# Scores of two slots at a time, and feed-forward parts shared out over pairs of rounds, in an attention and feed-forward layer

### What does this kernel compute?

```python
x = x + layernorm(attn(layernorm(x)))      # x: 32 x 2048 x 1024
x = x + layernorm(ffn(layernorm(x)))

def attn(h):                               # 16 heads of 64, window 512
    q, k, v = rope(h @ Wq.T + bq), rope(h @ Wk.T + bk), h @ Wv.T + bv
    # block of 512 queries against its own and the previous 512 keys
    p = softmax(where(band, q_blk @ k_ctx.T / 8, min))   # i <= j <= i + 512
    return (p @ v_ctx) @ Wo.T + bo

def ffn(h):
    prev = shift_by_one_row(h)
    xr, xk = mu_r * h + (1 - mu_r) * prev, mu_k * h + (1 - mu_k) * prev
    return sigmoid(xr @ W_r.T) * (square(relu(xk @ W_k.T)) @ W_v.T)
```

### What was edited?

Rounds are taken in pairs, and a pair is cut into as many beats as a round has slots. In a beat TensorE issues the scores of two slots one after the other and then a share of the 16, 14 or 12 parts of the pair; one attention group, if due, stands behind the first part. ScalarE takes the two exponentials first and then the evictions of the beat, with the `older` passes all in the first pair of rounds. VectorE does mixes 5 to 7 before the second mask of round 0 instead of behind it. The work itself stays the same.

```diff
--- before.py
+++ after.py
@@ -136,6 +136,19 @@
 
 
     SC0 = [8 * sum(len(slots_of(i)) for i in range(it)) for it in range(NIT + 1)]
+
+    def beats(it, rr):
+
+        ns = len(slots_of(it))
+        parts = [(r, i) for r in (2 * rr, 2 * rr + 1) for i in range(8 if r < 4 else 6)]
+        cut = [len(parts) * t // ns for t in range(ns + 1)]
+        return [(divmod(2 * ns * rr + 2 * t, ns), divmod(2 * ns * rr + 2 * t + 1, ns), parts[cut[t]:cut[t + 1]])
+                for t in range(ns)]
+
+    def attends_in(it, rr, t):
+
+        ns = len(slots_of(it))
+        return [(r, hd) for r in range(7) for hd in range(2) if ((r + 1) * ns - 1) // 2 + 1 + hd == ns * rr + t]
 
     def n_qk(it, p, wi, half):
         return 16 * it + 4 * p + 2 * wi + half + 1
@@ -659,44 +672,32 @@
         for it in range(NIT + 1):
             att, nxt, fin = has(it), has(it + 1), has(it - 1)
             b = it - 1
-            for r in range(8):
-                def fill(i):
-
-                    g, part = i // 2, i % 2
-                    if r == 0:
-                        if att:
-                            v_second(it, 4 + g, part)
-                    elif fin:
-                        if r < 3:
-                            k_group(b, 4 * r - 4 + g, part)
-                        elif r == 3:
-                            r_group(b, g, part)
-                        elif g == 0:
-                            r_group(b, r, part)
-                        elif g < 3:
-                            f_group(b, 2 * r - 9 + g, part)
-
-                ns = len(slots_of(it))
-                if att:
-                    scores(it, r, 0)
-                fill(0)
-                if att:
-                    scores(it, r, 1)
-                fill(1)
-                if att:
-                    scores(it, r, 2)
-                    if r > 0:
-                        attend(it, r - 1, 0)
-                fill(2)
-                if att and ns == 5:
-                    scores(it, r, 3)
-                fill(3)
-                if att:
-                    scores(it, r, ns - 1)
-                    if r > 0:
-                        attend(it, r - 1, 1)
-                for i in range(4, 8):
-                    fill(i)
+            def fill(r, i):
+
+                g, part = i // 2, i % 2
+                if r == 0:
+                    if att:
+                        v_second(it, 4 + g, part)
+                elif fin:
+                    if r < 3:
+                        k_group(b, 4 * r - 4 + g, part)
+                    elif r == 3:
+                        r_group(b, g, part)
+                    elif g == 0:
+                        r_group(b, r, part)
+                    elif g < 3:
+                        f_group(b, 2 * r - 9 + g, part)
+
+            for rr in range(4):
+                for t, (first, second, parts) in enumerate(beats(it, rr)):
+                    if att:
+                        scores(it, *first)
+                        scores(it, *second)
+                    for i, (r, part) in enumerate(parts):
+                        fill(r, part)
+                        if att and i == 0:
+                            for ar, hd in attends_in(it, rr, t):
+                                attend(it, ar, hd)
             if att:
                 attend(it, 7, 0)
             if nxt:
@@ -890,8 +891,8 @@
                     mask(it, r, 0)
                 if fin:
                     if r == 0:
-                        mix(b, 3)
-                        mix(b, 4)
+                        for m in range(3, 8):
+                            mix(b, m)
                     elif r == 1:
                         square(b, 0)
                     elif r == 2:
@@ -913,8 +914,8 @@
                     mask(it, r, 1)
                 if fin:
                     if r == 0:
-                        for m in range(5, 10):
-                            mix(b, m)
+                        mix(b, 8)
+                        mix(b, 9)
                     elif r == 1:
                         square(b, 1)
                         mix(b, 10)
@@ -1069,36 +1070,26 @@
                     elif i == 0:
                         tanh(b, r)
 
-            for r in range(8):
+            for rr in range(4):
                 ns = len(slots_of(it))
-                if att:
-                    exp(it, r, 0)
-                    exp(it, r, 1)
-                evict(r, 0)
-                if att:
-                    exp(it, r, 2)
-                if fin and r == 0:
-                    older(b, 4)
-                if att and ns == 5:
-                    exp(it, r, 3)
-                evict(r, 1)
-                if fin and r < 3:
-                    older(b, (5, 10, 14)[r])
-                if att:
-                    exp(it, r, ns - 1)
-                evict(r, 2)
-                if fin and r < 3:
-                    older(b, (6, 11, 15)[r])
-                evict(r, 3)
-                if fin and r == 0:
-                    older(b, 7)
-                    older(b, 8)
-                    older(b, 9)
-                elif fin and r == 1:
-                    older(b, 12)
-                    older(b, 13)
-                if fin and r > 4:
-                    norm_f(b, r - 5)
+                for t, (first, second, parts) in enumerate(beats(it, rr)):
+                    if att:
+                        exp(it, *first)
+                        exp(it, *second)
+                    if fin and rr == 0:
+                        older(b, 4 + 2 * t)
+                    for r, part in parts:
+                        if part % 2 == 1:
+                            evict(r, part // 2)
+                    if fin and rr == 0:
+                        older(b, 5 + 2 * t)
+                        if t == ns - 1:
+                            for m in range(6 + 2 * t, 16):
+                                older(b, m)
+                    if fin and rr > 1 and t == ns // 2 and 2 * rr > 4:
+                        norm_f(b, 2 * rr - 5)
+                    if fin and rr > 1 and t == ns - 1:
+                        norm_f(b, 2 * rr - 4)
             for g in range(4):
                 if nxt:
                     v_copy(it + 1, g)
```

### Where does the old version spend its time?

The page is one execution under the profiler, slowest core; times in us unless marked ns, Lnnn a source line. Parts: engine busy times, 40 slices in busy tenths (PEclk is TensorE's granted clock), DMA queues, the critical chain, the costliest instruction groups (busy, mean ns, idle before and its releaser), DMA issues.

```text
span 2322.5 us, 37664 instructions; the slowest of 8 cores (2293.6 to 2322.5 us)
## 1 busy us (share of the span) xinstructions
PE 2007.9 (86%) x13456; PEld 866.4 (37%) x13456; DVE 1587.8 (68%) x3082; ACT 1220.2 (53%) x1453; POOL 672.5 (29%) x740
## 2 busy tenths in 40 slices
PE   2625898999989899998989999898999999898947
PEld 0212343443434344343434334343443434343413
DVE  2423877776777767678687867667787777778554
ACT  2320673837455473746636383655726374664733
POOL 0322505042151504114050503215050412405021
PEclk9857999999999999999999999999999999999978
DMA  8896576656658665655756655674566655575331
GB/s 226 287 317 158 156 157 186 157 153 160 176 155 199 158 145 158 174 166 148 193 169 162 201 139 160 153 194 136 151 197 172 174 162 163 148 176 164 90 96 63
DMA packets 302754, 388.96 MB, mean 167 GB/s; under 512 B 215792, under 2 KB 215920, under 8 KB 298992
## 3 DMA queue, kind: packets, MB, share of 16 engines
q1 hardware_dynamic: 285296, 323.64, 52.7%
q10 hardware_dynamic: 17280, 62.92, 8.8%
HBM read 292.11 MB, written 44.04 MB: 145 GB/s over the span
## 4 chain that ended last, share of the span: by engine, by line
PE 57%; DMA 13%; POOL 9%; ACT 9%; DVE 6%; issue 3%; SPq 3%; ACTq 1%; POOLq 0%; DVEq 0%
PE pj L595 10%; PE pj L618 9%; PE pj L571 9%; DMA h2T<-ht 7%; PE av L550 7%; PE pj L639 6%; POOL yb L1178 5%; PE sB L532 3%; PE sA L532 3%; ACT oa L1041 3%; ACT P L985 3%; PE sA L504 2%; PE sA L470 2%; PE sB L470 2%; PE pj L488 2%
## 5 line engine op out<-in xcount | busy, mean ns | idle before, releaser
L985 ACT ACTIVATE P<-sB,small 128x1024 bf16<-128x1024 f32 (+1 forms) x304 | 324.6, 1068 | 143.5 <-PE sB L532 142.7
L1144 POOL TENSOR_TENSOR small<-small 128x1 f32<-128x1 f32 x128 | 81.5, 640 | 1096.9 <-DVE small L737 1096.9
L985 ACT ACTIVATE P<-sA,small 128x1024 bf16<-128x1024 f32 (+2 forms) x304 | 311.0, 1023 | 70.0 <-PE sA L532 62.7
L571 PE MATMUL pj<-xk,ring 128*128 128x512 bf16 x1024 | 263.8, 400 | 61.7 <-DVE xk L863 61.7
L595 PE MATMUL pj<-ring,xr 128*128 128x512 bf16 x1024 | 254.4, 380 | 4.8 <-DVE xr L863 4.2
L550 PE MATMUL av<-vx,P 128*128 128x65 bf16 x4480 | 184.8, 196 | 82.9 <-DVE P L814 82.0
L504 PE MATMUL sB<-hfm,ring 128*128 128x512 bf16 x960 | 223.7, 387 | 34.6 <-DVE P L788 34.6
L1012 ACT ACTIVATE yb<-yb,small 128x1024 f32<-128x1024 f32 x64 | 75.9, 1233 | 333.5 <-POOL small L1156 333.5
L618 PE MATMUL pj<-res,kact 128*128 128x512 bf16 x1024 | 249.5, 379 | 0.0
L504 PE MATMUL sA<-hfm,ring 128*128 128x512 bf16 x960 | 216.9, 379 | 26.1 <-DVE P L788 26.1
L1041 ACT ACTIVATE oa<-h2T,small 128x512 f32<-128x512 bf16 x256 | 174.3, 721 | 117.1 <-DMA h2T<-ht 116.2
(11 more groups left out here) (81 smaller groups left out, 2953.8 us busy)
## 6 DMA issues: line engine op xcount, KB each, us to landing
xs<-x SPq DMA_DIRECT2D x94, 512.0 KB, 4.9
ring<-wk_bf SPq DMA_DIRECT2D x64, 512.0 KB, 5.9
ring<-wr_bf SPq DMA_DIRECT2D x64, 512.0 KB, 5.3
out<-yb SPq DMA_DIRECT2D x64, 512.0 KB, 4.9
ring<-wk_bf ACTq DMA_DIRECT2D x60, 512.0 KB, 6.6
oa<-x SPq DMA_DIRECT2D x34, 512.0 KB, 7.8
ring<-wv_bf SPq DMA_DIRECT2D x30, 512.0 KB, 6.7
ring<-wq_bf SPq DMA_DIRECT2D x30, 512.0 KB, 7.1
```

What stands on the lines that cost most here:

```text
L571: m = e.matmul(pj[dk % 2][:, :], t[:, o:o + 128], xk[:, BS * ci:BS * (ci + 1)], start=ci == 0, stop=ci == 7)
L985: e.activation(out=view(buf, BS * s + qlo, [[2560, 2], [1, BS - qlo]]), in_=view(sS[i % 2], qlo, [[BS, 2], [1, BS - qlo]]), func=AF.Exp, s ...
```

### How fast was the old version?

| | before |
|---|---|
| time, median of 3 runs | 2317.29 us (2315.37 to 2317.3) |
| profiled execution, slowest core | 2322.5 us |
| TensorE busy | 2007.9 us (86%) |
| VectorE busy | 1587.8 us (68%) |
| ScalarE busy | 1220.2 us (53%) |
| GpSimd busy | 672.5 us (29%) |
| chain that ended last | TensorE 57%, DMA 13%, GpSimd 9%, ScalarE 9%, VectorE 6% |

### What was expected?

TensorE was taken to bound rounds 4 to 7 and ScalarE rounds 0 and 1. Terms of 1.6 + 1.5 + 1.0 = 4.1 us per block, less some tenths, in 15 passes gave about 55 us: 2262 us, range 2236 to 2300.

### Did it help?

Run time went down by 2.5%.

The changed kernel takes 2261.8 us (median of 4 runs, 2257.0 to 2458.6) against 2317.3 us: ratio 0.975, with a 95% interval of 0.9729 to 0.9771.

The account below looks back on a forecast made before the run.

Parts of the forecast that it names:

- Where the limits are: TensorE busy 34.30 of 34.30 us in rounds 4 to 7; ScalarE sets the pace in rounds 0 and 1, 19.31 of 22.00 us.
- The switch: Rounds 2 to 7: 2.5 fewer switches per round from scores to other work, 0.11 us each, 1.6 us a block.
- The mix brought forward: Before the first feed-forward matmul: one exponential and one eviction fewer bring its mix forward by 1.0 + 0.47 us.
- The wait in round 2: Start of round 2: TensorE's wait shrinks by 1 us or so, as later older passes finish by round 1's end.
- The clock: Rounds 0 and 1: a granted clock of 0.92 was read, but no term was given to it.
- Evictions behind two exponentials: In a TensorE beat of about 3.4 us, exponentials (2.00 us), a 0.6 us eviction and the next scores still fit.
- The sum: 1.6 + 1.5 + 1.0 = 4.1 us per block, less some tenths, in 15 of 17 passes, about 55 us.
- The other side: Exponentials before a bank-freeing eviction make TensorE wait about 0.3 us in each of 20 beats, 2335 us; chance of slower 0.09.

### Why was the prediction right?

The main cause of the gain of 55 us (2317.3 to 2261.8 us, ratio 0.975) is double. One half is that TensorE changes half as often between the 64-row scores and the 128-row matmuls, which costs 0.21 us each time there and back. With only the second scores of each beat moved away from the first, the changed kernel took 2294.8 us, ratio 0.9908, so that 1.6 of the 2.5% are gone; pairing put alone into the kernel before brought 1.3% (2286.2 us). The other half is that the input of the first feed-forward matmul is ready earlier. With the early mixes taken back the changed kernel took 2291.4 us, ratio 0.9894, so that 1.4% are gone; early `older` passes and mixes alone in the kernel before brought 1.3% (2287.3 us). The two halves stand side by side only with the beats of the full change: put together into the kernel before, without the beats, they brought 1.8%, with an interval of 1.3 to 2.3% (2281.0 us). Within each half a part of the gain is TensorE's clock, which the prediction left out: 1.4 of the 5.3 us that a five-slot pass lost.

Point by point:

- *Where the limits are.* The prediction took rounds 4 to 7 as bound by TensorE and rounds 0 and 1 by ScalarE. That held. Rounds 4 to 7 are solid TensorE work after as before, and shortened from 34.3 to 32.0 us; early `older` passes and mixes alone left the stretch of rounds 3 to 7 at 47.0 us, and pairing alone left the way to the first `k_group` no shorter (14.1 against 13.6 us).
- *The switch.* It was priced at 0.11 us a pair, by the four matmuls that take 0.97 us behind scores and 0.86 us behind attention, and at 1.6 us a pass. The mechanism was right and the term was mis-sized by half: only the way out of the 64-row shape had been counted. The way in costs 0.10 us too, as the second group of a pair shows, which takes 0.22 us where one alone takes 0.32 us. With 0.21 us a pair, the twelve pairs from the first `r_group` on (rounds 3 to 7) make 2.5 us, and 2.4 us were measured, at a granted clock of 1.00 before and after. In rounds 0 to 2, where scores wait for exponentials, the other eight pairs brought 0.9 us and not 1.7.
- *The mix brought forward.* 1.5 us a pass were forecast, from one exponential and one eviction less ahead of `older` 7. From the first `older` pass to the first `k_group` it is 13.6 to 12.0 us, 1.6 us. The count left out that VectorE's order is a condition of it: with mixes 5 to 7 behind the second mask, the changed kernel takes 14.2 us for this stretch, while the same reordering of VectorE alone gives nothing in the kernel before (ratio 0.9993, 0.9968 to 1.0019).
- *The wait in round 2.* One us a pass less waiting was an estimate, and this step missed. From the first `k_group` to the first `r_group` the pass lost 1.0 us, but TensorE's gaps there grew, from 0.8 to 1.4 us over all cores. The stretch is shorter because 0.7 us of work at the same clock went with the switches, and 0.9 us with the lower clock: 46 of 88 five-slot passes before had a piece at the lower clock there and took 22.9 us in place of 21.4 us, none did after. That the term has the measured size is luck.
- *The clock.* The prediction read the 0.92 and gave it no term. In the kernel before, the pieces at the lower clock in this stretch begin around the end of the wait for the first `k_group`, from 0.6 us before its start to 1.6 us behind it. That wait is 2.2 us on average. With that wait at 0.4 us (the full change) or 0.6 us (early `older` passes and mixes alone) no pass of 88 had one there; with the early mixes taken back it was 2.8 us, and 72 had one. The length of the wait is not all of it, as with the pairing alone it was still 1.8 us and none had one. No kernel changed the clock alone.
- *Evictions behind two exponentials.* The prediction held that a beat of about 3.4 us has room for both exponentials, an eviction and the next scores. With pairing and early mixes in the kernel before, and so only two parts between the pairs, scores waited 53.2 us in all for exponentials (20.1 us with the full change), and the two changes brought 1.81% where their single gains sum to 2.55%. The full change brings 2.5%, and 3 us more in each five-slot pass than the two without it. The prediction gave the sharing out of the parts no value of its own; it, or the new order of ScalarE that comes with it, is what lets the other two gains stand side by side. Which of the two was not taken apart.
- *The sum.* 4.1 us a pass in 15 passes, rounded down to 55 us, was forecast. Measured are 5.3 us in each of the twelve five-slot passes and 0.5 us in each of the three four-slot ones, in a pair of executions that lie further apart than the medians. The range and the direction held. That the centre was met is luck in part: the switch was priced too low and the clock left out, against a wait in round 2 that did not shrink and three passes that gained next to nothing.
- *The other side.* That evictions behind exponentials would stall TensorE by 0.3 us in each beat did not come: rounds 4 to 7 have no wait at all in the window after, 32.00 of 32.00 us busy. In rounds 1 and 2 TensorE waits once a pass for a bank, 0.2 us.

### What carries over to other kernels?

When matmuls of two shapes alternate, read what a group costs by the starts around it, alone and behind its like: the busy time of the groups hides the price of the change at both ends. To halve the changes one needs as many buffers free at once as groups are put together, so there must be enough other work between the pairs for the consumer to release both. Where two engines feed one wait in turn, moving the order on one of them may be worth nothing, or cost, unless the other moves with it. And before a stretch with gaps is priced by its gaps alone, compare passes of the same kernel at either clock: here the lower clock cost 1.5 us where it came.

### What did the runs show of the hardware that was not expected?

- Coming into the 64-row shape costs TensorE as much as leaving it: 0.10 and 0.11 us at full clock. Both are booked as busy: with the same 13456 matmuls TensorE's busy time fell by 69 us, and by 47 us when it is weighted with the granted clock.
- Behind another one, a scores group (64x512 for each of two heads) takes TensorE 0.22 us, and alone 0.32 us.
- The clock can fall around the end of a wait of TensorE, and it did so in some passes and not in others of the same kernel: between the first `k_group` and the first `r_group` in 46 of 88 passes behind a wait of 2.2 us on average (22.9 against 21.4 us for the stretch), in 72 of 88 behind 2.8 us, in none behind 0.4 us.
